# Routers that choose before the softmax, and attention sums stored the other way round, in a two-layer language-model tower

## The chip, the cores and the metric

The kernel runs on one core of a Trainium2 chip. The metric is the device time of one execution in microseconds; several executions are timed, and their median counts.

## The reference

Token rows (2 x 1024 tokens of 256 values) pass through two layers, each an attention and a mixture of experts, with a layer norm ahead of each and the result added to the rows. Layer 0 has softmax attention; layer 1 has a polynomial attention in Chebyshev features of order 0 to 10. Cut to what matters here:

```
# layer 0, router
probs = softmax(x @ gate_w + gate_b)
topk_probs, topk_idx = top_k(probs, 2)
cw = sum(one_hot(topk_idx, 8) * topk_probs[..., None], axis=2)
# layer 1, router
probs = softmax(x @ gate_w.T)
topw, sel = top_k(probs, 2)
topw = topw / sum(topw)
combine = sum(one_hot(sel, 8) * topw[..., None], axis=1)
# layer 1, attention (q, k clipped to -1..1, m = 0..10)
tq, tk = cheb_features(q, 11) * beta, cheb_features(k, 11)
kv  = einsum('bhskm,bhsv->bhkmv', tk, v)
out = einsum('bhsdm,bhdmv->bhsv', tq, kv)
```

## The kernel before

The tower is a sequence of blocks: embedding and softmax attention, router 0, experts 0 with the polynomial attention behind them, router 1, experts 1. Within a block each engine has its own program in a fixed order, and semaphores join them; the next block starts when all engines have ended the block before.

**Routers (`stage_router`).** After the layer norm, TensorE makes the logits and VectorE has them as 16 tiles of 128 tokens by 8 experts, 128 values in each partition (`mem.lg`). VectorE subtracts each token's maximum (L936), and a memset (L938) tells ScalarE, which takes the exponential in place (L897). VectorE waits for it, sums, takes the reciprocal and multiplies (L940 to L942). Then, twice, it finds the largest (L951), marks it (L952), weights the marks so that the first of equal ones wins (L953, L955, L956), and takes the chosen one out (L959). The sum of the two masks (L961) is what TensorE waits for: it counts with it how many tokens each expert has, and where each token stands (L1124 to L1130). Meanwhile VectorE multiplies the probabilities with the mask (L964), in layer 1 divides by their sum (L966 to L968), and SP's queue stores the rows (L860). VectorE then waits for the counts (L986), works out the slots of the rows, and ends with the row numbers (L1066); GpSimd gathers rows by them in the block that follows. In layer 0 TensorE has a quarter of the shared expert (L754) ahead of the counting, ScalarE its gate functions (L763), and VectorE its gated products (L770) ahead of L986.

**Polynomial attention (`stage_chebyshev`).** Blocks c = 0 to 3 are keys and values, 4 to 7 queries. VectorE clips a block (L1704 or L1698) and forms odd orders (`product`, L1715); ScalarE forms even ones (`square`, L1609, L1612). TensorE sums keys against values (`sum_kv`, L1797) into PSUM, 11 orders of 32 columns for each half o and batch b. VectorE turns these sums in blocks of 32 x 32 (`turn_sums`, L1722) and `assemble` mixes the orders: for the even and the odd orders a product (L1733) of a small matrix with the turned sums, a reduction over x (L1735), and a mask (L1736). VectorE's order, written out by hand, is: orders of block c, then for c from 3 to 6 `turn_sums` (c = 3 and 4 only), `assemble`, `clip(c + 1)`. TensorE's order at the end is `times_kv(4)`, `project_q(6)` (L1780), `times_kv(5)`, `project_q(7)`, `times_kv(6)`, `times_kv(7)` (L1821). `times_kv(c)` waits for the assembled sums and, for c of 6 and 7, until ScalarE's `keep_out(c - 2)` (L1619) has emptied the banks; that stands in ScalarE's order behind the squares of orders 2 and 4 of block c.

**Experts 1.** 39 tiles of rows, each with 2 MB of weights loaded by SP's queue (L1176), a first product (L1464) and a second (L1490).

Of the kernel before, what the change touches and what calls it, by code (L numbers as in the profile page):

```python
# [23 lines left out]
ALU = mybir.AluOpType  # L24
ACT = mybir.ActivationFunctionType
AX = mybir.AxisListType

P = 128
B, S, D = 2, 1024, 256
T = B * S  # L30
NT = T // P
# [7 lines left out]
NE = 8  # L39
# [4 lines left out]
M = 11  # L44
# [34 lines left out]
K_DOWN = K_LT + NE * NE  # L79
# [121 lines left out]
def keep_turned(nc, act, mem, c, turned, xT_ready, to=None, bank=lambda c: 2 * c, ks=range(KD)):  # L201
    to = mem.xT if to is None else to
    for k in ks:
        act.wait_ge(turned, 2 * c + k + 1)
        nc.scalar.activation(to[:, k, c * N:(c + 1) * N], mem.ps[:, bank(c) + k, :], ACT.Copy).then_inc(xT_ready, 1)

def root_scale_keep(nc, act, mem, use, scale_ready, xn_ready, turned, xT_ready):

    last = NT // 4 - 1  # L210
    before = (use // 2) * last
    norm_root(nc, act, mem, use, 0)
    norm_root(nc, act, mem, use, 1)
    scale_rows(nc, act, mem, 0, scale_ready, xn_ready, before)
    for c in range(NT // 4):
        if c + 2 <= last:
            norm_root(nc, act, mem, use, c + 2)
        if c + 1 < last:
            scale_rows(nc, act, mem, c + 1, scale_ready, xn_ready, before)
        keep_turned(nc, act, mem, c, turned, xT_ready, ks=range(KD) if c < last else (0,))  # L220
# [538 lines left out]
def shared_gate(nc, act, mem, c, gs):  # L759

    act.wait_ge(mem.s_up, c + 1)
    for f in range(F0 // P):
        nc.scalar.activation(gs[:, f, :], mem.ps[:, S_UP + f, :], ACT.Silu,  # L763
                             bias=mem.b1_shared[:, f:f + 1]).then_inc(mem.s_gate, 1)
# [31 lines left out]
def stage_router(nc, mem, io, sem, layer):  # L796

    t = f"c{layer}_"
    if layer == 0:
        a = Arena(mem.arena, mem.layer0_at)  # L800
# [4 lines left out]
    else:  # L805
        a = Arena(mem.arena, 4 * ROW)
# [16 lines left out]
    gate_in, projected, h_ready, logits, shifted, exped, mask_ready, counted, slots_ready = mem.router_once  # L823
# [12 lines left out]
    with nc.Block() as block:  # L836
# [46 lines left out]
        @block.scalar  # L883
        def _(act):
            def mark_tokens():
                act.wait_ge(tile_known, layer + 1)
                nc.scalar.activation(marks[:, :, 0, :], at_tile, ACT.Copy,
                                     scale=mem.const[:, K_TOK:K_TOK + 1]).then_inc(marked, 1)

            if layer == 0:  # L890
                for c in range(NT // 4):
                    keep_turned(nc, act, mem, c, turned0, kept0, to=aT)
            root_scale_keep(nc, act, mem, use, scale_ready, xn_ready, turned, xT_ready)
            act.wait_ge(by_expert, 2 * layer + 1)
            nc.scalar.activation(lgT[:, 0:N // 2], mem.ps[:, 0, 0:N // 2], ACT.Copy).then_inc(by_expert_kept, 1)
            act.wait_ge(shifted, layer + 1)
            nc.scalar.activation(mem.lg[:, :], mem.lg[:, :], ACT.Exp).then_inc(exped, 1)  # L897
            if layer == 0:
                act.wait_ge(mem.experts_in, 16 * 5)
                for c in range(HERE):  # L900
                    if c == 1:
                        mark_tokens()
                    shared_gate(nc, act, mem, c, gs[:, c])
            else:
                mark_tokens()

        @block.vector
        def _(dve):
            link = step_counter(dve, step)
            const = mem.const  # L910
# [12 lines left out]
            lg = mem.lg[:, :].rearrange("p (i e) -> p i e", i=NT)  # L923
# [9 lines left out]
            else:  # L933
                link(nc.vector.tensor_copy(lg4, l_ps))
            link(nc.vector.tensor_reduce(mem.s16[:, :], lg, AX.X, ALU.max))
            link(nc.vector.tensor_tensor(lg, lg, mem.s16[:, :, None].broadcast_to([P, NT, NE]), ALU.subtract))  # L936

            nc.vector.memset(mem.r2[:, :], 0.0).then_inc(shifted, 1)  # L938
            dve.wait_ge(exped, layer + 1)
            link(nc.vector.tensor_reduce(mem.s16[:, :], lg, AX.X, ALU.add))  # L940
            link(nc.vector.reciprocal(mem.s16[:, :], mem.s16[:, :]))
            link(nc.vector.tensor_tensor(lg, lg, mem.s16[:, :, None].broadcast_to([P, NT, NE]), ALU.mult))  # L942

            lower = const[:, K_LT:K_LT + NE * NE].rearrange("p (e f) -> p e f", e=NE)
            left = mem.scratch[:, :].rearrange("p (i e) -> p i e", i=NT)
            best = cmp[:, 0, 0:NT * NE].rearrange("p (i e) -> p i e", i=NT)
            first = cmp[:, 1, 0:NT]
            for k in range(TOP_K):
                src = lg if k == 0 else left
                sel = mem.mask[:, k, :].rearrange("p (i e) -> p i e", i=NT)  # L950
                link(nc.vector.tensor_reduce(mem.s16[:, :], src, AX.X, ALU.max))  # L951
                link(nc.vector.tensor_tensor(best, src, mem.s16[:, :, None].broadcast_to([P, NT, NE]), ALU.is_equal))  # L952
                link(nc.vector.tensor_tensor(best, best, const[:, None, K_DOWN:K_DOWN + NE].broadcast_to([P, NT, NE]),  # L953
                                             ALU.mult))
                link(nc.vector.tensor_reduce(first, best, AX.X, ALU.max))  # L955
                link(nc.vector.tensor_tensor(sel, best, first[:, :, None].broadcast_to([P, NT, NE]), ALU.is_equal))  # L956
                if k == 0:

                    link(nc.vector.scalar_tensor_tensor(left, sel, -2.0, lg, ALU.mult, ALU.add))  # L959
            mask = mem.mask_bf[:, :].rearrange("p (i e) -> p i e", i=NT)  # L960
            nc.vector.tensor_tensor(mem.mask_bf[:, :], mem.mask[:, 0, :], mem.mask[:, 1, :], ALU.add).then_inc(mask_ready, 1)  # L961
            cw = mem.xw[:, :, C_W:C_W + NE]
            dve.wait_ge(mask_ready, layer + 1)
            link(nc.vector.tensor_tensor(cw, lg, mask, ALU.mult))  # L964
            if layer == 1:
                link(nc.vector.tensor_reduce(mem.s16[:, :], cw, AX.X, ALU.add))  # L966
                link(nc.vector.reciprocal(mem.s16[:, :], mem.s16[:, :]))
# [212 lines left out]
def stage_experts(nc, mem, io, sem, layer):  # L1180
# [65 lines left out]
    def fixed(j):  # L1246
        return type(j) is int

    following = stage_chebyshev(nc, mem, io, sem) if layer == 0 else None

    with nc.Block() as block:
# [264 lines left out]
def stage_chebyshev(nc, mem, io, sem):  # L1516
# [9 lines left out]
    a = Arena(mem.arena, 0)  # L1526
# [6 lines left out]
    w_in = a.take(KD * 3 * D).rearrange("p (k n) -> p k n", k=KD)  # L1533
    assert a.at <= mem.w1_at
    kv = a.take(2 * B * M * 32).rearrange("p (o b m c) -> p o b m c", o=2, b=B, m=M)
    turned_kv = a.take(4 * M * 32).rearrange("p (n m c) -> p n m c", n=4, m=M)
    mixed_kv = a.take(M * 32).rearrange("p (m c) -> p m c", m=M)
    terms = a.take(len(EVENS) ** 2 * 32)
    spare = mem.xw[:, :, :].rearrange("p i c -> p (i c)")
# [5 lines left out]
    SUMS, RING = 0, (4, 5, 6, 7)  # L1545
# [12 lines left out]
    sums_turned, h_ready, w_out_in = sem("e_sums_turned"), sem("e_h"), sem("e_w_out")  # L1558
# [99 lines left out]
    def on_vector(dve):  # L1658
        link = step_counter(dve, step)
# [58 lines left out]
        def turn_sums(b):  # L1718

            dve.wait_ge(used, 2 * b + 2)  # L1720
            for o in range(2):
                nc.vector.transpose(turned_kv[:, 2 * b + o, :, :].rearrange("p m c -> p (m c)"),  # L1722
                                    mem.ps[:, SUMS + 2 * b + o, 0:M * 32]).then_inc(sums_turned, 1)

        def assemble(b, o):

            block = mem.const[:, K_BLOCK:K_BLOCK + 32]
            dve.wait_ge(sums_turned, 2 * b + 2)
            for first, n, x0 in ((0, len(EVENS), 0), (1, len(ODDS), len(EVENS) ** 2)):
                t = terms[:, 0:n * 32 * n].rearrange("p (y c x) -> p y c x", y=n, c=32)  # L1730
                g = mix[:, o, x0:x0 + n * n].rearrange("p (y x) -> p y x", y=n)
                own = turned_kv[:, 2 * b + o, first:M:2, :].rearrange("p x c -> p c x")
                link(nc.vector.tensor_tensor(t, g[:, :, None, :].broadcast_to([P, n, 32, n]),  # L1733
                                             own[:, None, :, :].broadcast_to([P, n, 32, n]), ALU.mult))
                link(nc.vector.tensor_reduce(mixed_kv[:, first:M:2, :], t, AX.X, ALU.add))  # L1735
            nc.vector.tensor_tensor(kv[:, o, b, :, :], mixed_kv, block[:, None, :].broadcast_to([P, M, 32]),  # L1736
                                    ALU.mult).then_inc(kv_ready, 1)
            dve.wait_ge(kv_ready, 2 * b + o + 1)
# [128 lines left out]
def build_tower(nc, io, out):  # L1867
    with ExitStack() as ctx:
        def sb(name, shape, dt=F32):
            return ctx.enter_context(nc.sbuf_tensor(name, shape, dt))[(slice(None),) * len(shape)]  # L1870
# [4 lines left out]
        mem = Memory()  # L1875
# [23 lines left out]
        mem.ve, mem.r2, mem.sd, mem.rstd, mem.shift = (sb(n, [P, NT]) for n in ("ve", "r2", "sd", "rstd", "shift"))  # L1899

        mem.lg = sb("lg", [P, NT * NE])
        mem.s16 = sb("s16", [P, NT])
        mem.scratch = sb("scratch", [P, NT * NE])
        mem.mask = sb("mask", [P, 2, NT * NE])
# [17 lines left out]
        a = Arena(mem.arena, 0)  # L1922
# [12 lines left out]
        a = Arena(mem.arena, 0)  # L1935
# [9 lines left out]
        a = Arena(mem.arena, mem.gu_at)  # L1945
# [128 lines left out]
```

## Time and profile before

| what | value |
|---|---|
| median of 3 runs | 1338.82 us (1337.71 to 1339.58) |
| the profiled execution | 1336.13 us, its span 1334.2 us |
| TensorE busy | 1229.5 us (92%) |
| VectorE busy | 705.1 us (53%) |
| ScalarE busy | 515.2 us (39%) |
| GpSimd busy | 232.9 us (17%) |

In the rows, PE is TensorE's matmul, PEld its weight load, DVE VectorE, ACT ScalarE, POOL GpSimd, SP SyncE; L with a number is a line of the kernel. Times are in microseconds from the span's start unless they are said to be ns.

### The profile page before, as it was taken

Reading aid. Unit: us, or ns where it says so; the run is one execution under the profiler, and the core shown is the slowest. Engines: PE = TensorE matmul, PEld = TensorE weight load, DVE = VectorE, ACT = ScalarE, POOL = GpSimd, SP = SyncE. Lnnn points to the kernel's source line nnn. Section 1 sums busy time; section 2 is a strip of 40 time slices with the busy share of each in tenths; the row PEclk is TensorE's granted clock in tenths of the full one; section 3 lists DMA queues with packets and bytes.
Section 4 is the critical chain, followed back from the end, with each engine's and each line's share of the span. In section 5 each row is a group of like instructions: output and inputs, shape, how many; then the busy total and the mean of one; then the engine's idle time right before and its main releaser. Section 6 shows DMA issues by size and latency. Waiting matters only on the chain. (4 is left out here: it accounts for less than half of the span.)

```text
span 1334.2 us, 22188 instructions
## 1 busy us (share of the span) xinstructions
PE 1229.5 (92%) x7596; PEld 746.2 (56%) x7597; DVE 705.1 (53%) x1386; ACT 515.2 (39%) x1001; POOL 232.9 (17%) x251
## 2 busy tenths in 40 slices
PE   3979999999999998899988998839999999999996
PEld 2612333323333254555545432539999999999995
DVE  6797888878888326666657597561111111111111
ACT  1517777767777744233325633411111111111110
POOL 5030000000000002265630000011222222222211
PEclk9969999999999999999998998959999999999998
DMA  4545302320300042222233000647666666666661
GB/s 126 169 138 156 58 16 36 50 41 12 49 2 3 1 171 68 61 82 72 85 114 116 1 2 2 257 164 255 215 213 215 219 220 225 223 224 225 216 211 12
DMA packets 49871, 157.64 MB, mean 118 GB/s; under 512 B 7938, under 2 KB 30018, under 8 KB 43524
## 3 DMA queue, kind: packets, MB, share of 16 engines
q1 hardware_dynamic: 37798, 134.39, 31.0%
q0 software_dynamic: 12000, 22.30, 7.8%
q8 instruction: 44, 0.72, 0.2%
q14 instruction: 29, 0.23, 0.1%
HBM read 133.90 MB, written 23.67 MB: 118 GB/s over the span
## 5 line engine op out<-in xcount | busy, mean ns | idle before, releaser
L574 DVE TENSOR_REDUCE NM<-banks 128x1 f32<-128x1024 f32 x256 | 300.5, 1218 | 60.8 <-PE banks L620 60.1
L554 ACT ACTIVATE arena<-banks 128x512 f32<-128x512 f32 x512 | 266.5, 603 | 99.8 <-PE banks L651 97.6
L1464 PE MATMUL banks<-arena 128*128 128x128 f32 x2496 | 286.9, 276 | 1.6 <-DMA arena<-in_gu 1.6
L1464 PEld LDWEIGHTS banks<-arena 128*128 128x128 f32 x2496 | 283.7, 193 | 1.9 <-issue 1.9
L1490 PE MATMUL banks<-arena 128*128 x780 | 182.4, 381 | 4.3 <-DVE arena L1418 1.8
L1403 DVE TENSOR_TENSOR arena<-arena,banks 128x1024 f32<-128x1024 f32 x39 | 47.7, 1222 | 253.9 <-PE banks L1464 253.9
L620 PE MATMUL banks<-arena 96*128 96x512 bf16 x512 | 168.6, 402 | 6.8 <-DVE NM L574 3.1
L651 PE MATMUL banks<-arena 99*128 99x512 bf16 x512 | 153.0, 384 | 4.1 <-issue 2.8
L1490 PEld LDWEIGHTS banks<-arena 128*128 128x128 f32 x780 | 142.1, 190 | 23.5 <-issue 7.4
L660 PE MATMUL banks<-arena 128*32 128x512 f32 x1024 | 145.6, 608 | 0.0
L1355 ACT ACTIVATE arena<-banks 128x256 f32<-128x256 f32 x78 | 29.5, 378 | 259.4 <-PE banks L1445 259.3
L1158 POOL DMA_INDIRECT arena<-rows,next_ids x70 | 68.6, 981 | 331.8 <-DVE next_ids L1382 315.6
L651 PEld LDWEIGHTS banks<-arena 99*128 99x128 bf16 x512 | 40.2, 97 | 131.1 <-DVE NM L574 73.4
L620 PEld LDWEIGHTS banks<-arena 96*128 96x128 bf16 x512 | 48.2, 98 | 111.2 <-ACT arena L554 46.1
L1348 ACT ACTIVATE arena<-banks 128x512 f32<-128x512 f32 x78 | 42.3, 594 | 130.4 <-PE banks L1464 130.4
L1455 PE MATMUL banks<-arena 128*128 x156 | 75.3, 605 | 0.0
L1423 DVE TENSOR_SCALAR arena<-banks,arena 128x256 f32<-128x256 f32 x39 | 18.9, 484 | 105.1 <-PE banks L1490 105.1
L1301 POOL DMA_INDIRECT out_rows<-arena x39 | 61.8, 1585 | 48.8 <-DVE arena L1423 38.4
L496 POOL CAST MP<-NM 128x16 bf16<-128x16 f32 x16 | 3.2, 198 | 252.7 <-DVE NM L574 252.7
L1158 POOL DMA_INDIRECT arena<-rows,row_ids x8 | 7.7, 963 | 225.2 <-POOLq L836 198.6
L1821 PE MATMUL banks<-arena 32*32 32x512 f32 x704 | 41.7, 625 | 5.1 <-ACT xT L1619 5.1
L1715 DVE SCALAR_TENSOR_TENSOR arena<-arena 128x1024 f32<-128x1024 f32 x32 | 37.4, 1219 | 13.7 <-ACT arena L1612 12.6
(187 smaller groups left out, 1158.6 us busy)
## 6 DMA issues: line engine op xcount, KB each, us to landing
arena<-in_gu SPq DMA_DIRECT2D x39, 2048.0 KB, 7.7
arena<-qk_parts SPq DMA_DIRECT2D x96, 128.0 KB, 5.6
arena<-in_dn SPq DMA_DIRECT2D x8, 1024.0 KB, 7.9
qk_parts<-arena SPq DMA_DIRECT2D x16, 384.0 KB, 3.0
arena<-in_w SPq DMA_DIRECT2D x1, 4608.0 KB, 18.3
rows<-xw SPq DMA_DIRECT2D x2, 2176.0 KB, 8.6
arena<-parts SPq DMA_DIRECT2D x8, 512.0 KB, 7.5
arena<-in_w SPq DMA_DIRECT2D x1, 2304.0 KB, 8.9
```

The costliest lines, as they stand in the source:

```text
L554: nc.scalar.activation(mem.e[:, u % 4, j * N:(j + 1) * N], mem.ps[:, pair_of(unit_mod(s, qb, u)).start + j, :], ACT.Exp).then_inc(exp_done, 1)
L574: nc.vector.tensor_reduce(mem.NM[:, qb, mb:mb + 1], mem.ps[:, pair, :], AX.XY, ALU.max, negate=True).then_inc(ms_free, 1)
L620: ins = nc.tensor.matmul(mem.ps[:, pair.start + kh, :], QO[0:KROWS, s, hh, q0:q0 + P], KO[0:KROWS, s, hh, kh * N:(kh + 1) * N], start=True ...
L651: nc.tensor.matmul(mem.ps[:, bank + j, :], KO[0:KMAX, s, hh, kc * P:(kc + 1) * P], QO[0:KMAX, s, hh, qb * N:(qb + 1) * N], start=True, sto ...
L660: ins = nc.tensor.matmul(mem.ps[32 * hh:32 * hh + 32, 6 + qb, :], mem.vst[:, s, kc, hh, :], mem.e[:, u % 4, j * N:(j + 1) * N], start=(kc ...
L1158: nc.gpsimd.indirect_dma_start(out=xg[:, s, :], out_offset=None, in_=mem.rows[layer], in_offset=bass.IndirectOffsetOnAxis(ap=ids.bitcast(U ...
L1301: nc.gpsimd.indirect_dma_start(out=acc, out_offset=bass.IndirectOffsetOnAxis(ap=meta[:, (s - LAG) % 4, NE:NE + 1].bitcast(U32), axis=0), i ...
L1348: ins = nc.scalar.activation(g[:, p, q * N:(q + 1) * N], mem.ps[:, GU[0] + q, :], ACT.Gelu)
L1403: nc.vector.tensor_tensor(hT[:, p, :, :].rearrange("p c t -> p (c t)"), g[:, p, :], mem.ps[:, GU[1]:GU[1] + 2, :].rearrange("p a b -> p (a ...
L1455: ins = nc.tensor.matmul(mem.ps[:, GU[p], :], xgT[:, p, k, :], w[:, k, :], start=(k == 0), stop=(k == KD - 1))
L1464: ins = nc.tensor.matmul(at, mem.gu[:, p, k, f * P:(f + 1) * P], xgT[:, p, k, :], start=(k == 0), stop=(k == KD - 1))
L1490: ins = nc.tensor.matmul(mem.ps[:, Y, 0:D], hT[:, p, c, :], w2[:, c, :], start=(c == 0), stop=(c == FT - 1))
```

## The change

Both routers choose on the shifted logits. The exponential is written to a buffer of its own (`mem.probs`), and the subtraction itself tells ScalarE. The largest shifted logit is 0, so the first choice compares with 0 in one operation fused with the weighting; the chosen one is taken out by adding a very large negative number. Sum and reciprocal of the softmax follow behind the mask addition. In the attention the turned sums are stored with the order as the innermost index (a step of 11 words between columns) and no longer with the column innermost.

```diff
-            nc.scalar.activation(mem.lg[:, :], mem.lg[:, :], ACT.Exp).then_inc(exped, 1)
+            nc.scalar.activation(mem.probs[:, :], mem.lg[:, :], ACT.Exp).then_inc(exped, 1)
...
-            link(nc.vector.tensor_tensor(lg, lg, mem.s16[:, :, None].broadcast_to([P, NT, NE]), ALU.subtract))
-
-            nc.vector.memset(mem.r2[:, :], 0.0).then_inc(shifted, 1)
-            dve.wait_ge(exped, layer + 1)
-            link(nc.vector.tensor_reduce(mem.s16[:, :], lg, AX.X, ALU.add))
-            link(nc.vector.reciprocal(mem.s16[:, :], mem.s16[:, :]))
-            link(nc.vector.tensor_tensor(lg, lg, mem.s16[:, :, None].broadcast_to([P, NT, NE]), ALU.mult))
-
+            nc.vector.tensor_tensor(lg, lg, mem.s16[:, :, None].broadcast_to([P, NT, NE]),
+                                    ALU.subtract).then_inc(shifted, 1)
+            dve.wait_ge(shifted, layer + 1)
...
+            down = const[:, None, K_DOWN:K_DOWN + NE].broadcast_to([P, NT, NE])
             for k in range(TOP_K):
-                src = lg if k == 0 else left
                 sel = mem.mask[:, k, :].rearrange("p (i e) -> p i e", i=NT)
-                link(nc.vector.tensor_reduce(mem.s16[:, :], src, AX.X, ALU.max))
-                link(nc.vector.tensor_tensor(best, src, mem.s16[:, :, None].broadcast_to([P, NT, NE]), ALU.is_equal))
-                link(nc.vector.tensor_tensor(best, best, const[:, None, K_DOWN:K_DOWN + NE].broadcast_to([P, NT, NE]),
-                                             ALU.mult))
+                if k == 0:
+                    link(nc.vector.scalar_tensor_tensor(best, lg, 0.0, down, ALU.is_equal, ALU.mult))
+                else:
+                    link(nc.vector.tensor_reduce(mem.s16[:, :], left, AX.X, ALU.max))
+                    link(nc.vector.tensor_tensor(best, left, mem.s16[:, :, None].broadcast_to([P, NT, NE]), ALU.is_equal))
+                    link(nc.vector.tensor_tensor(best, best, down, ALU.mult))
...
-                    link(nc.vector.scalar_tensor_tensor(left, sel, -2.0, lg, ALU.mult, ALU.add))
+                    link(nc.vector.scalar_tensor_tensor(left, sel, -3.0e38, lg, ALU.mult, ALU.add))
...
+            dve.wait_ge(exped, layer + 1)
+            link(nc.vector.tensor_reduce(mem.s16[:, :], probs, AX.X, ALU.add))
             dve.wait_ge(mask_ready, layer + 1)
-            link(nc.vector.tensor_tensor(cw, lg, mask, ALU.mult))
+            link(nc.vector.tensor_tensor(probs, probs, mask, ALU.mult))
+            link(nc.vector.reciprocal(mem.s16[:, :], mem.s16[:, :]))
+            link(nc.vector.tensor_tensor(cw, probs, mem.s16[:, :, None].broadcast_to([P, NT, NE]), ALU.mult))
...
-    turned_kv = a.take(4 * M * 32).rearrange("p (n m c) -> p n m c", n=4, m=M)
+    turned_kv = a.take(4 * M * 32).rearrange("p (n c m) -> p n c m", n=4, m=M)
...
-                nc.vector.transpose(turned_kv[:, 2 * b + o, :, :].rearrange("p m c -> p (m c)"),
-                                    mem.ps[:, SUMS + 2 * b + o, 0:M * 32]).then_inc(sums_turned, 1)
+                nc.vector.transpose(turned_kv[:, 2 * b + o, :, :].rearrange("p c m -> p m c"),
+                                        mem.ps[:, SUMS + 2 * b + o, 0:M * 32].rearrange("p (m c) -> p m c", m=M)).then_inc(sums_turned, 1)
...
-                own = turned_kv[:, 2 * b + o, first:M:2, :].rearrange("p x c -> p c x")
+                own = turned_kv[:, 2 * b + o, :, first:M:2]
```

## Rows read from the trace of the kernel before

**Rows 1.** The page: the span and the instructions.

```profile
span 1334.2 us, 22188 instructions
```

**Rows 2.** Chain that ended last: start, duration, what.

```profile
897.58 8.59 DMA arena<-in_gu
...
906.27 7.38 PE banks L1464 x64
```

**Rows 3.** Timeline of router 0: start, duration, what, idle before and its releaser.

```profile
518.39 7.03 PE L754 MATMUL banks<-xT,arena 128*128 128x512 f32 x16
...
519.24 0.78 DVE L936 TENSOR_TENSOR lg<-lg,s 128x128 f32<-128x128 f32 x1
...
525.04 0.29 DVE L961 TENSOR_TENSOR mask_bf<-mask 128x128 bf16<-128x128 f32 x1
...
525.50 1.28 ACT L763 ACT_TABLE_LOAD   x1 [5.00 <-PE banks L754]
...
527.52 1.41 DVE L770 SCALAR_TENSOR_TENSOR arena<-banks,b_shared,arena 128x512 f32<-128x512 f32 x2 [1.53 <-ACT arena L763]
...
528.98 8.83 PE L754 MATMUL banks<-xT,arena 128*128 128x512 f32 x16 [2.42 <-DVE arena L770]
```

**Rows 4.** Timeline of router 1, same columns.

```profile
866.32 0.29 DVE L936 TENSOR_TENSOR lg<-lg,s 128x128 f32<-128x128 f32 x1
...
866.79 0.31 ACT L897 ACTIVATE lg<-lg 128x128 f32<-128x128 f32 x1 [1.54 <-DVE r L938]
...
868.06 0.29 DVE L951 TENSOR_REDUCE s<-lg 128x16 f32<-128x128 f32 x1
...
871.62 0.29 DVE L961 TENSOR_TENSOR mask_bf<-mask 128x128 bf16<-128x128 f32 x1
...
871.97 0.29 PE L1124 MATMUL banks<-mask_bf,zero_bf 128*128 128x128 bf16 x1 [6.33 <-DVE mask_bf L961]
...
873.00 0.61 PE L1130 MATMUL banks<-mask_bf,ones_bf 128*128 128x8 bf16 x16
...
873.65 0.17 DVE L986 COPY small<-banks 128x8 f32<-128x8 f32 x1 [0.48 <-PE banks L1130]
...
889.55 0.20 DVE L1066 SCALAR_TENSOR_TENSOR row_ids<-arena 128x39 int32<-128x39 f32 x1
```

**Rows 5.** VectorE's groups by shape: busy us and mean ns, idle before.

```profile
L1733 DVE TENSOR_TENSOR arena<-lg,arena 128x1152 f32<-128x1152 f32 x4 | 8.7, 2164 | 0.0
...
L1733 DVE TENSOR_TENSOR arena<-lg,arena 128x800 f32<-128x800 f32 x4 | 6.2, 1558 | 0.1
...
L1043 DVE TENSOR_TENSOR arena<-const,arena 128x1248 f32<-128x1248 f32 x2 | 2.9, 1458 | 0.1
...
L1722 DVE STREAM_TRANSPOSE arena<-banks 128x352 f32<-128x352 f32 x4 | 1.9, 522 | 0.0
...
L956 DVE TENSOR_TENSOR mask<-arena 128x128 f32<-128x128 f32 x4 | 1.2, 292 | 0.1
```

**Rows 6.** Timeline of the polynomial attention's end, one engine at a time.

```profile
780.47 9.67 PE L1821 MATMUL banks<-arena 32*32 32x512 f32 x176
...
803.40 3.70 PE L1780 MATMUL banks<-xT,arena 128*128 128x512 f32 x8
811.08 12.63 PE L1821 MATMUL banks<-arena 32*32 32x512 f32 x176 [3.98 <-ACT xT L1619]
824.85 9.68 PE L1821 MATMUL banks<-arena 32*32 32x512 f32 x176 [1.14 <-ACT xT L1619]
...
806.40 1.29 DVE L1704 TENSOR_SCALAR arena<-banks 128x512 f32<-128x512 f32 x2
...
809.87 1.06 ACT L1619 ACTIVATE xT<-banks 128x512 f32<-128x512 f32 x2
```

**Rows 7.** Windows: length; PE, PEld, DVE, ACT, POOL busy; granted clock; DMA.

```profile
813.00:815.00 2.00, 2.00 (x29) 0.51 (x18) 2.00 (x2) 0.86 (x1) 0.00 (x0) 0.50 0.00 0
...
530.00:532.00 2.00, 2.00 (x4) 0.77 (x3) 1.77 (x7) 0.00 (x0) 0.00 (x0) 0.60 1.09 361
```

More of the change, by code:

```diff
@@ L962, in _ @@
             cw = mem.xw[:, :, C_W:C_W + NE]
+            probs = mem.probs[:, :].rearrange("p (i e) -> p i e", i=NT)
+            dve.wait_ge(exped, layer + 1)
+            link(nc.vector.tensor_reduce(mem.s16[:, :], probs, AX.X, ALU.add))
             dve.wait_ge(mask_ready, layer + 1)
-            link(nc.vector.tensor_tensor(cw, lg, mask, ALU.mult))
+            link(nc.vector.tensor_tensor(probs, probs, mask, ALU.mult))
+            link(nc.vector.reciprocal(mem.s16[:, :], mem.s16[:, :]))
+            link(nc.vector.tensor_tensor(cw, probs, mem.s16[:, :, None].broadcast_to([P, NT, NE]), ALU.mult))
             if layer == 1:
@@ L1901, in build_tower @@
         mem.lg = sb("lg", [P, NT * NE])
+        mem.probs = sb("probs", [P, NT * NE])
         mem.s16 = sb("s16", [P, NT])
```

## The prediction

> **What bounds the kernel now.** I read the page first, then the chain of work that ended last, then the timelines of the three places that the diff touches (the routers of the two expert layers, and the polynomial attention between them), and last VectorE's groups by shape.
>
> The program takes one span of 1334.2 us [rows 1]. The chain that ended last, followed back, runs on TensorE from 906.27 us to the end, tile after tile of the second expert layer, and gets there through one weight load that starts at 897.58 [rows 2]. The reader is to see that nothing in the diff lies on that long stretch: its length stays. What the change can do is let it begin earlier. All that lies ahead of it is a sequence of stages that begin when the stage before has ended, so a microsecond taken off the end of a stage comes off the total, as long as the next one has no other reason to wait.
>
> In the first router (layer 0) VectorE works through its short operations while TensorE computes the shared expert, 16 matmuls from 518.39 for 7.03 us, that is until 525.42 [rows 3]. The mask addition (L961) begins at 525.04, so VectorE and TensorE are ready at nearly the same moment.
>
> In the second router (layer 1) TensorE has nothing of the kind. It sits idle for 6.33 us until the mask comes, and counts; VectorE's next operation on the path, L986, starts at 873.65, and from there VectorE works almost without a break to the row numbers, L1066 at 889.55 [rows 4]. Here the path is VectorE's.
>
> In the polynomial attention VectorE alternates between powers, clips and `assemble`, and TensorE has two idle stretches, each ended by ScalarE: 3.98 us ahead of the 176 matmuls of `times_kv(6)` at 811.08, and 1.14 us ahead of those of `times_kv(7)` at 824.85 [rows 6]. Neither ScalarE nor TensorE is the cause. ScalarE's `keep_out(4)` (L1619 at 809.87) stands in its queue behind the squares of block 6, and those wait for `clip(6)` (L1704, 806.40 + 1.29 = 807.69) on VectorE. So VectorE sets the end of this stage.
>
> **The change in the routers.** Short VectorE operations follow each other at one pitch: from L951 at 868.06 to L961 at 871.62 there are eleven steps, (871.62 - 868.06)/11 = 0.324 us each [rows 4]. Between the subtraction (866.32) and the mask addition (871.62) lie 5.30 us now. The change removes a memset, the wait for ScalarE's exponential, the sum, the reciprocal, the product, one maximum and one of two element-wise operations. What is left is the subtraction itself and nine more (one fused operation, maximum, compare, fused, maximum, compare, product, maximum, compare), ten steps, 3.24 us. So the mask addition starts at 869.56 instead of 871.62: 2.06 us earlier. The exponential (0.31 us, at 866.79) has then long ended when its sum is taken.
>
> Three operations come back behind the mask. Layer 1 then has sum, product, reciprocal, product, and the three that it had already: seven steps of at most 0.324 us, two of them reciprocals that are a little shorter, about 2.20 us. VectorE is free for L986 at 869.56 + 0.32 + 2.20 = 872.08. TensorE's counting (871.97 to 873.00 + 0.61 = 873.61 now) moves up by 2.06 us and ends at 871.55, so VectorE itself decides. L986 moves from 873.65 to 872.08: **1.57 us** off. The bounds: 2.06 us if the operations behind the mask were all hidden by the counting, about 1.1 us if every step is a tenth slower. The store of the rows on SP's queue and the table of experts move up with it; the gathers still wait for L1066, so they move up by the same 1.57 us, and with them the weight load at 897.58 [rows 2].
>
> In layer 0 I cost it at nothing. The subtraction starts at 519.24 and takes 0.78 there, so the mask would start at 520.05 + 9 x 0.324 = 522.97, two microseconds early. But TensorE's shared expert covers that: it ends at 525.42, ScalarE's table load follows it at 525.50, the two gated products on VectorE (L770) follow that at 527.52, and only behind them stands L986 in VectorE's queue [rows 3]. The added operations end before 525. Without the shared expert the same edit would be worth 2.07 us here.
>
> **The change in the attention.** `assemble` multiplies 1152 and then 800 elements (L1733). Two-operand operations of VectorE elsewhere go by a straight line: 292 ns for 128 elements, 1458 ns for 1248, so 1.041 ns an element; by that the two would take 1358 and 992 ns. They take 2164 and 1558: 806 and 566 ns more, which is 0.70 and 0.71 ns an element [rows 5]. An excess that goes by the element, not by the short inner row (6 and 5 elements, 4.2 and 3.5 ns a row), points at the operand that is read with a step of 64 words. After the change it is read with a step of 2 words. I take the whole excess as gone: 1.37 us for each `assemble`, of which there are four in a row in VectorE's order. The bounds are nothing and 1.37.
>
> The transposes (L1722, 522 ns for 352 elements) now write with a step of 11 words in place of 1. On the straight line above 352 elements come to 525 ns, so today nothing is lost on them [rows 5]. No row shows a wide step on a write; the bounds are nothing and the excess above, 352 x 0.70 = 0.25 us each, four times. I take nothing, since the slow operation is the only one with a wide step and its write has none. One rule of the Trainium skill (SBUF — State Buffer, "Specifications (TRN2)") is that fp32 data comes in lines of 16 bytes and that each move to a new line costs unless a line is hit twice. The excess on L1733 agrees, and by the same rule a step of 2 words is free while the transposes' writes would pay; that is the third case below.
>
> Now along the stage. The turning and assembling precede the clips in VectorE's order, so `clip(6)` ends 3 x 1.37 = 4.11 us earlier and `keep_out(4)` at 810.93 - 4.11 = 806.82. TensorE is done with `project_q(7)` at 803.40 + 3.70 = 807.10. What is late next is therefore TensorE itself: `times_kv(6)` starts at about 807.2, and since TensorE comes to it without a pause I give it the 9.67 us of `times_kv(4)` in place of 12.63, so that it ends at 816.9 [rows 6]. (The 12.63 were partly at half clock after the long pause, 0.50 in the window from 813 [rows 7].) `times_kv(7)` waits for `keep_out(5)`, which VectorE's chain sets: four savings, 5.48 us, so 824.85 becomes 819.37.
>
> That opens a pause of 2.5 us on TensorE where there was one of 1.14. A pause of 2.42 us ahead of the matmuls at 528.98 was followed by a fall of the granted clock from 2.4 to 1.2 GHz (0.60 in the window from 530) and 8.83 us for 16 matmuls that took 7.03 at full clock [rows 3, 7]: 1.80 us. The pause of 1.14 had no such effect. I charge 1.80 us. The stage ends 5.48 - 1.80 = **3.68 us** earlier.
>
> **Sum.** 1.57 + 3.68 = 5.25 us. The profiled execution took 1336.13 us, its span 1334.2 and 1.9 around it; it becomes 1330.9. The median of the runs shown is 1338.82, which is 2.7 above that execution; the same 5.25 off it gives 1333.6 us, my prediction.
>
> **Rivals.**
> 1. The clock stays up in `times_kv(7)`. For it: the pause is only a little longer than 2.4 us and preceded by dense matmuls, not by small counting ones. Against it: the two pauses of 2.4 and 4.0 were both followed by half clock. Gain 1.57 + 5.48 = 7.05, time 1331.8.
> 2. The transposes' writes pay 0.25 us each, 0.98 in all: gain 4.27, time 1334.5. For it: they cross as many lines as the slow read did. Against it: a write need not be waited for.
> 3. The read at a step of 2 words still pays half the excess: four times 0.69 is 2.74, less 1.80 plus 1.57, gain 2.5, time 1336.3. For it: every second element still is on new ground.
> 4. The excess of L1733 has nothing to do with the step but with the four-dimensional shape, which stays. Then the turning does nothing and 1.57 us remain: 1337.3. Against it: the excess by element is equal in the two shapes, and L956, with inner rows of 8, shows none. A sentence of the Trainium skill (VectorE: DVE Perf Modes, "Mode 1× (REGULAR) — the baseline") says that this mode works with strange steps at one result a cycle, which would support this rival; 2164 against 1358 ns speaks against it.
> 5. Slower: the turned write makes STREAM_TRANSPOSE much longer, because it drains element by element to spread places. Four of them are on the path, so the gain is used up once each takes 5.25/4 = 1.31 us more than its 0.52. At 2.6 us each the loss is 8.3 and the time 1341.9. Against it: that would be 7 ns an element, and the slowest large operation among VectorE's rows needs 1.9.
>
> **How the numbers follow.** Forecast 0.45, rival 1 0.20, rival 2 0.17, rival 3 0.07, rival 4 0.08, rival 5 0.03. The range goes from 1331.0 (rival 1 and some scatter) to 1337.0, which takes in rival 3 and leaves out rival 4, rival 5 and the fastest edge of rival 1, less than 2 in 10. The bound of 0.2%, 2.7 us, is about what a measurement of this kernel can tell from no change. The forecast and rivals 1 and 2 are faster by more than that (0.82) and rival 3 lies at the edge (I give it 0.02 of faster and 0.05 of the same); rival 4 is within it; rival 5 is slower. So 0.84, 0.13, 0.03.
>
> **What would show it.** In the profile after: the mask addition of layer 1 some 3.2 us behind the subtraction, and L986 directly behind VectorE's last product, with no wait for TensorE; in layer 0 an L986 that stands where it stood; the two multiplications of `assemble` at about 1.36 and 0.99 us; transposes still at 0.52; `times_kv(6)` directly behind `project_q(7)` and of 9.7 us; a pause of 2 to 3 us ahead of `times_kv(7)`, with a granted clock of 0.50 inside it. The prediction is wrong if the multiplications stay above 2 us, if the transposes grow past 1 us, or if the stage between the two ends later than 3 us ahead of where it did because TensorE lost its clock for longer.

## The result, and the profile after

The changed kernel takes 1333.3 us (median of 14 runs), the kernel before, timed beside it, 1338.28: a ratio of 0.9964 with a 95% interval of 0.9952 to 0.9976, that is 3.2 to 6.4 us off, 4.8 at the middle. The forecast was 1333.6. The profiled execution took 1333.31 us, its span 1331.5 where it was 1334.2 [rows 1].

Single executions scatter by several microseconds (1328.9 to 1337.7 after, 1334.1 to 1339.9 before), and part of it lies ahead of anything that the change touches: the subtraction of router 0 (L936) starts between 518.30 and 522.52 us in the seven profiles (these two and five of those below) whose programs are the same up to it. So the two traces are compared stretch by stretch, each from its own start.

Router 1, the timeline of the kernel after (start, duration, engine, line, operation, tiles), VectorE first and then the last counting matmuls of TensorE:

```profile
865.00 0.29 DVE L936 TENSOR_TENSOR lg<-lg,s 128x128 f32<-128x128 f32 x1
...
868.24 0.29 DVE L958 TENSOR_TENSOR mask_bf<-mask 128x128 bf16<-128x128 f32 x1
868.45 0.28 DVE L962 TENSOR_REDUCE s<-probs 128x16 f32<-128x128 f32 x1
...
870.30 0.29 DVE L970 TENSOR_TENSOR xw<-xw,s 128x128 f32<-128x128 f32 x1
870.51 0.16 DVE L988 COPY small<-banks 128x8 f32<-128x8 f32 x1
...
886.40 0.20 DVE L1068 SCALAR_TENSOR_TENSOR row_ids<-arena 128x39 int32<-128x39 f32 x1
...
869.61 0.61 PE L1132 MATMUL banks<-mask_bf,ones_bf 128*128 128x8 bf16 x16
```

From the subtraction to the mask addition are 3.24 us, where there were 5.30 [rows 4]. L988, the successor of L986, starts 5.51 us behind the subtraction and no longer 7.33: 1.82 us gained. It no longer waits for TensorE, whose counting ended at 870.22; VectorE's own tail is what decides. From there to the row numbers it is 15.89 us (15.90 before), so nothing is given back.

Router 0, the same kernel:

```profile
520.19 0.77 DVE L936 TENSOR_TENSOR lg<-lg,s 128x128 f32<-128x128 f32 x1
...
525.36 0.29 DVE L974 SCALAR_TENSOR_TENSOR xw<-mask,const 128x128 int32<-128x128 f32 x1
528.47 1.41 DVE L770 SCALAR_TENSOR_TENSOR arena<-banks,b_shared,arena 128x512 f32<-128x512 f32 x2 [2.81 <-ACT arena L763]
529.79 0.15 DVE L988 COPY small<-banks 128x8 f32<-128x8 f32 x1
...
529.93 7.13 PE L754 MATMUL banks<-xT,arena 128*128 128x512 f32 x16 [2.56 <-DVE arena L770]
```

VectorE is done earlier and then waits 2.81 us for ScalarE ahead of L770, in place of 1.53 [rows 3]. L988 stands 9.60 us behind the subtraction, where L986 stood at 528.84 before, 9.60 us too. Nothing is gained there.

The attention: VectorE's groups by shape (busy us, mean ns | idle before), then TensorE's last products.

```profile
L1735 DVE TENSOR_TENSOR arena<-lg,arena 128x1152 f32<-128x1152 f32 x4 | 5.5, 1380 | 0.0
...
L1735 DVE TENSOR_TENSOR arena<-lg,arena 128x800 f32<-128x800 f32 x4 | 4.1, 1032 | 0.1
...
L1724 DVE STREAM_TRANSPOSE arena<-banks 128x352 f32<-128x352 f32 x4 | 2.9, 801 | 0.0
```

```profile
804.84 3.70 PE L1782 MATMUL banks<-xT,arena 128*128 128x512 f32 x8
809.33 9.68 PE L1823 MATMUL banks<-arena 32*32 32x512 f32 x176 [0.79 <-ACT xT L1621]
822.02 11.30 PE L1823 MATMUL banks<-arena 32*32 32x512 f32 x176 [3.01 <-ACT xT L1621]
834.82 2.40 PE L732 MATMUL banks<-arena,xT 128*128 128x256 f32 x10 [1.51 <-PEq L1253]
```

On the mean the two multiplications lost 784 and 526 ns [rows 5], 1.31 us for each `assemble`; each transpose grew from 522 to 801 ns. The means hide a difference. In the first three of the four `assemble` the multiplications take 1.34 to 1.36 and 0.99 us; in the fourth, on the timeline, they take more:

```profile
811.69 1.47 DVE L1735 TENSOR_TENSOR arena<-lg,arena 128x1152 f32<-128x1152 f32 x1
...
814.58 1.15 DVE L1735 TENSOR_TENSOR arena<-lg,arena 128x800 f32<-128x800 f32 x1
```

`times_kv(6)` runs at full clock (granted clock 1.00), 9.68 us in place of 12.63 [rows 6]; `times_kv(7)` now has the long pause and 11.30 us. From the first transpose to its start are 50.34 us where there were 54.70 (4.36 less), and to the first product of the next block 63.14 where there were 65.86: 2.72 less.

Over the whole program: 1.5 us later ahead of the attention, 2.72 less in it, 0.13 less to the subtraction of router 1, 1.82 less in that router, and a weight load of 9.10 us where it was 8.59 [rows 2]. The long stretch of TensorE starts at 903.62 in place of 906.27, and the span ends 2.7 us earlier. This pair of executions shows less than the medians do: 0.95 of the 1.5 us is there before the first changed instruction (L936 of router 0 starts at 520.19, before at 519.24).

### The profile page after: what moved, and what is told of

Its sections match the earlier page's. It is cut to its first block and busy times, and to the rows that moved or that the text cites. A ratio compares the mean times of both kernels' runs of the same rounds, so it can differ in the third digit from the quotient of the medians.

```text
span 1331.5 us, 22184 instructions
## 1 busy us (share of the span) xinstructions
PE 1232.1 (93%) x7596; PEld 747.4 (56%) x7597; DVE 699.2 (53%) x1380; ACT 515.1 (39%) x1001; POOL 232.6 (17%) x251
## 5 line engine op out<-in xcount | busy, mean ns | idle before, releaser
L195 PE MATMUL banks<-const,xw 128*128 128x128 f32 x128 | 21.6, 301 | 24.4 <-DVE xw L157 19.0
```

## The experiments

**The two parts alone.** In the first kernel `turn_sums` and `assemble` are as before and only the routers are changed; in the second the other way round.

```diff
 # e1: the changed kernel with
-    turned_kv = ... rearrange("p (n c m) -> p n c m", n=4, m=M)
+    turned_kv = ... rearrange("p (n m c) -> p n m c", n=4, m=M)
-                own = turned_kv[:, 2 * b + o, :, first:M:2]
+                own = turned_kv[:, 2 * b + o, first:M:2, :].rearrange("p x c -> p c x")
 # (and the transpose that goes with it); e2: the kernel before with the reverse
```

> The router part alone; the attention's sums are stored as before. Theory (the parts are two separate stretches of VectorE's path and add up): from the subtraction of router 1 to L988 5.5 us, where before has 7.3 us; router 0 as before; 1.8 us off, about 1336.5. Rival (the router part is worth nothing of itself and all of the gain comes from the attention): 1338.3. The attention's stretch, from the first transpose to the next block's first product, stays at 65.9 us in both.

> The attention part alone; the routers as before. Theory: multiplications at 1.38 and 1.03 us, transposes at 0.80 us, 4.1 to 4.4 us earlier at the start of times_kv(7), of which the clock takes 1.6 back where it falls; the stretch from the first transpose to the next block's first product 63.1 us where before has 65.9; about 1335.5 with the fall of the clock, 1334 without. Rival (the clock takes all that VectorE gives): 65 us or more for the stretch and 1337.5 or more.

Routers alone: 1336.14 us, ratio to before 0.9996 (0.9982 to 1.0011). Attention alone: 1334.74, ratio 0.9977 (0.9965 to 0.9988). The first interval holds both the 1.8 us of the theory and nothing, so its time decides nothing; the trace does. The first fence is from the routers alone, the second from the attention alone, both timelines:

```profile
810.68 11.00 PE L1823 MATMUL banks<-arena 32*32 32x512 f32 x176 [3.98 <-ACT xT L1621]
824.50 9.68 PE L1823 MATMUL banks<-arena 32*32 32x512 f32 x176 [2.82 <-ACT xT L1621]
...
865.67 0.29 DVE L936 TENSOR_TENSOR lg<-lg,s 128x128 f32<-128x128 f32 x1
...
871.19 0.16 DVE L988 COPY small<-banks 128x8 f32<-128x8 f32 x1
```

```profile
808.45 9.67 PE L1821 MATMUL banks<-arena 32*32 32x512 f32 x176 [0.81 <-ACT xT L1619]
821.13 11.37 PE L1821 MATMUL banks<-arena 32*32 32x512 f32 x176 [3.01 <-ACT xT L1619]
...
864.30 0.29 DVE L936 TENSOR_TENSOR lg<-lg,s 128x128 f32<-128x128 f32 x1
...
871.64 0.17 DVE L986 COPY small<-banks 128x8 f32<-128x8 f32 x1 [0.48 <-PE banks L1130]
```

The router's stretch is 5.52 us with its part and 7.34 without; the attention's is 65.90 us (769.76 to 835.66) without its part and 63.21 (770.78 to 833.99) with it. Each part has its gain in its own place and none in the other's: in the traces they add up. The rival that the clock takes all that VectorE gives falls; in this execution it took 1.7 of 4.4.

**Where the attention's wait sits.** ScalarE's copies of the two first results move ahead of the squares that stood before them, once in the changed kernel and once in the kernel before.

```diff
+            if c >= 6:
+                keep_out(c - 2)
             square(c, 2)
             square(c, 4)
...
-            if c >= 6:
-                keep_out(c - 2)
```

> The changed kernel with ScalarE's keep_out(4) and keep_out(5) ahead of the squares of orders 2 and 4 of blocks 6 and 7. Theory (times_kv(6) and (7) start late only because ScalarE's queue holds the copy behind squares that wait for VectorE): times_kv(6) directly behind project_q(7), times_kv(7) directly behind it, both at 9.7 to 9.9 us and full clock, the stretch from the first transpose to the next block 58 us in place of 63.1, about 1328.3. Rival (times_kv waits for VectorE's clip and assembled sums anyway, so the copies' place is worth nothing): a pause of 2.5 to 3 us ahead of times_kv(7) stays, 1333.

> The kernel before with the same move in ScalarE's order. Theory: times_kv(6) directly behind project_q(7); times_kv(7) waits for the last assembled sums, which VectorE has at 820.2 on the clock of the trace of before, in place of 824.85, after a pause of 3 us that lets the clock fall; the stretch 61 to 63 us in place of 65.9, 1334 to 1336. Then turning the sums is still worth 3 to 5 us on top (this against the changed kernel with the same move). Rival (the copies' place is the whole cause, VectorE's speed is of no matter): as fast as the changed kernel with the same move but for the routers' 1.8 us, about 1330.

With the change: 1326.98 us, ratio 0.9928 (0.9913 to 0.9943), about 10 us below the kernel before and clear of the changed kernel's interval too. Without it: 1334.75, ratio 0.9981 (0.9969 to 0.9993). TensorE's timeline, first with the change, then without:

```profile
802.11 3.70 PE L1782 MATMUL banks<-xT,arena 128*128 128x512 f32 x8
805.74 19.48 PE L1823 MATMUL banks<-arena 32*32 32x512 f32 x352
826.71 14.05 PE L732 MATMUL banks<-arena,xT 128*128 128x256 f32 x64 [1.50 <-PEq L1253]
```

```profile
806.76 3.70 PE L1780 MATMUL banks<-xT,arena 128*128 128x512 f32 x8
810.39 2.89 PE L1821 MATMUL banks<-arena 32*32 32x512 f32 x48
813.52 7.10 PE L1821 MATMUL banks<-arena 32*32 32x512 f32 x128 [0.24 <-DVE arena L1715]
823.54 11.37 PE L1821 MATMUL banks<-arena 32*32 32x512 f32 x176 [2.92 <-DVE arena L1736]
```

With both, the 352 matmuls of `times_kv(6)` and `times_kv(7)` run as one stretch at full clock, and the stage takes 57.76 us (768.95 to 826.71). Without the turned sums TensorE waits 2.92 us for VectorE's last `assemble` itself (L1736), and the stage takes 62.89 us (773.52 to 836.41). So the wait that ended last sat in ScalarE's queue, VectorE's speed was behind it, and the two edits help each other. Off the 65.86 us of the kernel before, the turned sums alone take 2.72, the moved copies alone 2.97, and both together 8.10, since with both TensorE has no pause left ahead of `times_kv(7)` and no fall of its clock behind one. The kernel with both beats both kernels.

**What a step costs VectorE.** Fifteen operations are added at the end of the attention's program on VectorE. They read and write memory that nobody needs by then.

```diff
+        link(nc.vector.tensor_tensor(tt, gm, read(6, 1), ALU.mult))    # own[c, x] at 6c + x
+        link(nc.vector.tensor_tensor(tt, gm, read(11, 2), ALU.mult))   # at 11c + 2x, as after
...
+        link(nc.vector.tensor_tensor(tt, gm, read(1, 64), ALU.mult))   # at c + 64x, as before
+        link(nc.vector.transpose(spread(1), sums))                     # written at step 1
...
+        link(nc.vector.tensor_tensor(spread(11), two, two, ALU.mult))
```

> The changed kernel with fifteen operations of VectorE added at the end of the polynomial attention, into places that nobody reads: the 1152-element multiplication with its second operand read at steps of 1, 2 (two forms), 3, 4, 8 and 64 words, the 352-element transpose with its result written at steps of 1, 2, 4 and 11 words, and a plain 352-element product written at the same four steps. Theory (a step costs a read from some size on, and a transpose's write of any wide step): reads of 1.36 us at steps 1 and 2, 2.15 at 64, between them a rise; transposes of 0.52 at step 1 and 0.80 at step 11; plain products rise from 0.53 in the same way as the transposes. 
The added rows of its timeline: reads at steps 1, 2, 2, 3, 4, 8 and 64 (L1777 to L1783), transposes written at 1, 2, 4 and 11 (L1784 to L1787), plain products written at the same steps (L1788 to L1791):

```profile
823.46 1.35 DVE L1777 TENSOR_TENSOR arena<-lg,xw 128x1152 f32<-128x1152 f32 x1
824.85 1.36 DVE L1778 TENSOR_TENSOR arena<-lg,xw 128x1152 f32<-128x1152 f32 x1
...
827.63 1.75 DVE L1780 TENSOR_TENSOR arena<-lg,xw 128x1152 f32<-128x1152 f32 x1
829.42 2.29 DVE L1781 TENSOR_TENSOR arena<-lg,xw 128x1152 f32<-128x1152 f32 x1
831.74 2.24 DVE L1782 TENSOR_TENSOR arena<-lg,xw 128x1152 f32<-128x1152 f32 x1
834.01 2.11 DVE L1783 TENSOR_TENSOR arena<-lg,xw 128x1152 f32<-128x1152 f32 x1
836.16 0.55 DVE L1784 STREAM_TRANSPOSE arena<-banks 128x352 f32<-128x352 f32 x1
836.75 0.55 DVE L1785 STREAM_TRANSPOSE arena<-banks 128x352 f32<-128x352 f32 x1
837.33 0.80 DVE L1786 STREAM_TRANSPOSE arena<-banks 128x352 f32<-128x352 f32 x1
838.17 0.80 DVE L1787 STREAM_TRANSPOSE arena<-banks 128x352 f32<-128x352 f32 x1
...
839.55 0.53 DVE L1789 TENSOR_TENSOR arena<-xw 128x352 f32<-128x352 f32 x1
840.11 0.78 DVE L1790 TENSOR_TENSOR arena<-xw 128x352 f32<-128x352 f32 x1
840.93 0.78 DVE L1791 TENSOR_TENSOR arena<-xw 128x352 f32<-128x352 f32 x1
```

A step of 2 words cost nothing here, for a read and for a write; from 4 words on a read costs its full excess and a write too, and more distance costs no more. Step 3 lies between. The plain product is lengthened exactly as the transpose is, so the rival that the transpose itself is at fault falls. The second rival, lines of 16 bytes hit at least twice, is nearly right; only step 3 does not fit it, where some lines are hit twice and others once; 1.75 us, about midway, fits such a mixture. By the rule of the Trainium skill (SBUF — State Buffer, "Specifications (TRN2)") reads and writes at 2 words should be free, and the trace agrees, 1.36 and 0.55 us; the writes at 11 words should pay, and they do, 0.80. The Trainium skill (VectorE: DVE Perf Modes, "Mode 1× (REGULAR) — the baseline") says that weird strides work in this mode, and that it gives one result per cycle; that rate does not hold here at every step: the same product takes 1.35 us at step 1 and 2.29 at step 4. The whole of this kernel, 1343.6 us in one run, tells nothing, since the added work stands in the way of the next stage.

**Router 0 without its cover.** In both kernels the first quarter of the shared expert moves behind the counting.

```diff
-            if layer == 0:
-                pe.wait_ge(mem.experts_in, 16 * 5)
-                shared_up(nc, pe, mem, 0)
-
             pe.wait_ge(mask_ready, layer + 1)
...
             else:
+                pe.wait_ge(mem.experts_in, 16 * 5)
+                shared_up(nc, pe, mem, 0)
                 shared_up(nc, pe, mem, 1)
# on VectorE, shared_act of quarter 0 moves to the loop over at_row
```

> The changed kernel with the first quarter of the shared expert taken from ahead of the counting in router 0 and put behind it, on TensorE and VectorE. Theory (the router's part is worth nothing in router 0 only because that work covers it): from the subtraction to L986 or its successor 5.5 to 6.0 us where it is 9.6 now, as in router 1. Whether the time falls depends on the work that was moved; no change within 3 us is expected. Rival (router 0 has another wait, and the counts come late anyway): 8 us or more.

> The kernel before with the same move. Theory: from the subtraction to L986 7.3 to 7.8 us, so that the router's part is worth 1.8 us in router 0 too once the cover is gone; 1.5 to 2 us of it stay at the row numbers, L1066. Rival: the same distance in both, 8 us or more.

The first fence is of the changed kernel with the move, the second of the kernel before with it:

```profile
517.15 0.51 DVE L936 TENSOR_TENSOR lg<-lg,s 128x128 f32<-128x128 f32 x1
...
522.65 0.17 DVE L984 COPY small<-banks 128x8 f32<-128x8 f32 x1 [0.27 <-PE banks L1127]
```

```profile
521.35 0.57 DVE L936 TENSOR_TENSOR lg<-lg,s 128x128 f32<-128x128 f32 x1
...
528.95 0.17 DVE L982 COPY small<-banks 128x8 f32<-128x8 f32 x1 [1.09 <-PE banks L1125]
```

From the subtraction to the counts taken: 5.50 and 7.60 us, a difference of 2.10. With the cover it is 9.60 in both. That the router's part is worth nothing in router 0 only because the shared expert covers it is shown. As a kernel the move is no good: the row numbers come 32.12 and 33.16 us behind the subtraction (24.20 and 24.43 with the cover), since the moved work now stalls VectorE later. The 1.5 to 2 us that I expected to stay at the row numbers were 1.04, with TensorE's products at different clocks in the two traces. The times were 1337.25 (ratio 1.0001, 0.9984 to 1.0017) and 1349.28 (1.0088, 1.0057 to 1.0119). I had expected no change within 3 us: the changed kernel loses some 4 by the move, the kernel before 12. Most of the 12 can be placed: its profiled execution is 13.5 us longer than the one before, of which 8.73 lie between the subtraction of router 0 and the row numbers, 2.11 ahead of that, and 1.77 in the attention, where `times_kv(7)` took 11.37 us in place of 9.68. In the changed kernel the row numbers come 7.92 us later by the move, but the stretch from there to the first transpose is 2.63 us shorter and `times_kv(7)` kept its clock; why that stretch is shorter stays open.

## Why the prediction was right where it was, and where it was not

**Router 1.** The pitch of 0.324 us and the ten steps gave 3.24 us, and the trace shows 3.24. The gain at L986 was put at 1.57 us and is 1.82. What was mis-sized is the tail behind the mask: I gave every step the full pitch, but the sum of the probabilities starts 0.21 us behind the mask addition's start, and L988 starts 0.21 us behind the last product, because neither waits for the instruction ahead of it. That is 0.11 us twice, nearly all of the 0.25. VectorE was the one to decide, as forecast, and not the counting.

**Router 0.** Costed at nothing, and nothing it was (9.60 us in both). The cover that was named is the right one: without it the edit is worth 2.10 us there, where 2.07 was worked out.

**The attention's multiplications.** The whole excess was taken as gone, 1.37 us for each `assemble`. In the first three it went; in the fourth the multiplications kept 0.12 and 0.16 us, so the mean is 1.31. With the copies ahead of the squares the fourth took 1.35 and 0.99 us too, so this is not the layout; what it is stays open. The argument from the two shapes (the excess is equal by element, not by row) held: the measured steps show the cause by itself, and rivals 3 and 4 fall with 1.36 us at step 2 and 2.29 at step 4. One of the arguments against rival 4 was empty, though: L956 could show no excess, since its 292 ns are one of the two points through which the straight line was drawn.

**The transposes.** This step failed. I took nothing for their writes "since the slow operation is the only one with a wide step and its write has none". Each is 0.28 us longer; since two in a row overlap a little, VectorE loses 0.49 us at the first two (start of the first to the multiplication behind them) and 0.39 at the others, 0.88 in all. The upper bound was 0.25 each. Rival 2, with 0.98, is what happened here, and the argument against it, that a write need not be waited for, did not hold; rival 5 falls with 0.80 us. That no row showed a wide write was no reason to choose the lower end; the excess of the read was the nearest row there was.

**What is late next.** `times_kv(6)` was to start right behind `project_q(7)`; with the longer transposes ScalarE's copy came 0.79 us late. From the first transpose, the start of `times_kv(7)` moved by 4.36 us and not 5.48. VectorE's rows account for it: from the multiplications to the clip behind them the four `assemble` give 1.40, 1.37, 1.38 and 1.10 us, 5.25 in all, and the transposes take 0.88 of it back. The pause ahead of it was 3.01 us (2.5 forecast), and the clock took 1.62 us (1.80 forecast).

**The sum.** The two stretches give 2.72 + 1.82 = 4.54 us in the traces where 3.68 + 1.57 = 5.25 were forecast. The forecast had the attention 1 us too high and the router 0.25 too low. One of its signs of being wrong, a stage that ends less than 3 us earlier, came true by its number (2.72), but through the transposes and the fourth `assemble` and not through the clock. That the median is only 0.3 us from the forecast is partly luck: the interval of the ratio is 3 us wide, and the forecast started from 1338.82, the median of 3 runs, where 14 runs of the kernel before give 1338.28.

**The clock.** One thing was less certain than the sum made it. In the profile after, the granted clock was full for nearly all of the pause and fell at its end. The windows (length; PE, PEld, DVE, ACT, POOL busy; granted clock; DMA):

```profile
819.00:822.00 3.00, 0.01 (x1) 0.01 (x1) 2.18 (x2) 2.97 (x5) 0.00 (x0) 0.99 0.00 0
822.00:825.00 3.00, 2.98 (x32) 0.99 (x40) 2.45 (x3) 3.00 (x4) 0.00 (x0) 0.50 0.02 5
```

Behind pauses of nearly the same length `times_kv(7)` took 11.30, 11.37 and 11.37 us in three of the profiles above, but 9.68 behind 2.82 us with the routers alone. Two profiles with the attention of the changed kernel have the same pause and differ, first the one with the fifteen operations, then the one with router 0 uncovered:

```profile
821.10 11.35 PE L1858 MATMUL banks<-arena 32*32 32x512 f32 x176 [2.91 <-ACT xT L1621]
```

```profile
824.19 9.68 PE L1820 MATMUL banks<-arena 32*32 32x512 f32 x176 [2.91 <-ACT xT L1618]
```

The 1.80 us are not a fixed price but came in some executions and not in others: rival 1 and the forecast are both seen. What decides it is not shown.

## What to carry to other kernels

When an operation of VectorE is slower than the line through its neighbours, compare the excess by element and by row before blaming its shape: the same excess by element points at the step of an operand. A layout that takes a wide step away from a read often puts it on the write that fills the buffer; count both, and how often each is done (here 0.28 us four times against 1.31 four times). And when an engine waits for a copy, look at what stands ahead of the copy in its queue: moving it ahead of two squares took another 5.4 us off this stage (63.14 to 57.76), and 3.0 in the kernel before (65.86 to 62.89).

## What was not expected of the hardware

For fp32, a step of 2 words cost VectorE nothing, 4 words as much as 64 (2.29 and 2.11 us for 1152 elements, 1.35 at step 1), and writes paid as reads do: 0.25 us for 352 elements, whether transposed or not.

Granted clock differed from one profile to the next behind like pauses: the 16 matmuls of the shared expert took 8.83 us behind a pause of 2.42 us before [rows 3], where the granted clock was 0.60 from 530 to 532 [rows 7], and 7.13 behind 2.56 us after, where it was 1.00 throughout. Some of the scatter of single executions may come from this; how much was not measured.
